# Moving the third gate product and two ScalarE steps in a state-space and quantised FFN layer

## The chip, the cores and the metric

The kernel runs on the 8 cores of one Trainium2 chip as one program. Each core computes half a sequence of one of four batch entries, and no core waits for another. The metric is the device time of the slowest core in microseconds, lower is better.

## The reference, cut to what matters

The input is `(4, 512, 512)`. One layer is a pre-normalised selective state-space block and a pre-normalised FFN with 4-bit weights, each with a residual.

```python
proj = layernorm(x) @ W_in.T;  x, gate = proj[..., :1024], proj[..., 1024:]
x  = silu(causal_conv4(x) + conv_b)
ts, B, C = rms(split(x @ W_x.T, (32, 16, 16)))
dt = softplus(ts @ W_dt.T + b_dt)
state = state * exp(dt * A) + (dt * x) * B        # for each token; 1024 channels, 16 states
y = sum_n(state * C) + x * D
y = y * silu(gate)
x1 = x0 + y @ W_out.T
out = x1 + ffn(layernorm(x1))                     # GPTQ weights dequantised in the kernel
```

## The kernel before

A core owns 256 tokens (`OWN`) and recomputes the 256 tokens ahead of them (`HIST`), so that it can form the state with which its own tokens begin. Cores that own the first half of a sequence get zeros as their history. The 1024 channels are 8 tiles of 128 (`d`, 0 to 7).

The state at the start of the own tokens is not scanned but summed: each history token adds dt u B times the exponential of minus the summed later dt. A history "unit" `h` is half of a 128-token block; a tile has four (`2 * HB`). For a unit TensorE makes the exponents (`arguments(h)`, L721: two matmuls, each recorded as two, that use 32 rows of the array each), ScalarE takes the exponential in PSUM (`exponentials(h)`, L1051), VectorE multiplies by the turned dt u (`weighted(h)`, L1310, result `e_hist`), and TensorE contracts with B (`contract(d, tb)`, L737). After two contractions come a copy (L1070), a small product (L745) and a copy that give the carry; GpSimd adds it to the input of the scan (`enter`, L1567), and VectorE's scan of a group of four states (`scan_group(s)`, L1322) may begin. There are 32 such groups, four for each channel tile, and the later tiles' history work is spread over them.

Ahead of the units stands `tail_sums(d)` (L1300, VectorE), the reversed running sum of dt, and `turn_gain(d)` (L697, TensorE, two transposes), whose result ScalarE copies (`copy_turned(d)`, L1040).

The gate half of the input projection is eight products `gate(m)` (L649: four matmuls of 128x256 in fp32, eight records), each copied out of PSUM by ScalarE (`gate_raw(m)`, L983). Gates 0 to 3 are made ahead of the first group, the others later.

Every engine runs a list of its own in the order written; a wait blocks all that stands behind it. The banks matter here: `gate_p[2]` is bank 2, `arguments(2)` writes banks 2 and 3, `arguments(0)` banks 0 and 1, and `arguments(1)` and `arguments(3)` share banks 4 and 5. So `arguments(2)` waits for the third gate copy (`g_raw` 3) and for B to have been taken from bank 3, and `arguments(3)` for two finished `weighted` (`weighted_done` 2).

TensorE's list around the change is: `gate(1)`, the first dt product (L664, L665), the second (L657), four transposes of B and C (L680), `gate(2)`, `arguments(0)`, `turn_gain(0)`, `arguments(1)`, `arguments(2)`, `gate(3)`, `arguments(3)`, `contract(0, 0)`, `turn_gain(1)`, `arguments(4)`, `contract(0, 1)`, `turn_carry(0)`.

ScalarE's is: softplus of the second tile (L1012, L1017, L1019), `gate_raw(2)`, `copy_turned(0)`, `exponentials(0)`, a logarithm of the first tile (L1105), `exponentials(1)`, a logarithm of the second tile (L1109), `exponentials(2)`, `gate_raw(3)`, `exponentials(3)`, `copy_turned(1)`, `decays(0)` (L1064).

VectorE's is: `tail_sums(0)`, the product dt u (L393), B placed in `b_pad` (L1339, L1344), three short steps of softplus (L1353, L1371, L1373), `weighted(0)`, a dt step (L1377), `weighted(1)`, `weighted(2)`, `weighted(3)`, `tail_sums(1)`, `scan_group(0)`.

Of the kernel before, what the change touches and what calls it, by code (L numbers as in the profile page):

```python
# [117 lines left out]
def build(nc, x, live_in, w_in, conv_w, conv_b, w_x, w_dt, a_log, d_skip, group_mean, w_out,  # L118
# [55 lines left out]
    with ExitStack() as ctx:  # L174
# [178 lines left out]
        def by_vector(h):  # L353

            return h - sum(1 for pooled in POOLED if pooled < h)

        def weights_of(h):

            d, j = divmod(h, 2 * HB)
            tb, half = divmod(j, 2)  # L360
            by_block = dtu_t[:, d % RT, tb, 2 * BLK * half:2 * BLK * (half + 1)].rearrange(
                "p (r x) -> p r x", r=2).unsqueeze(2).broadcast_to([P, 2, NS, BLK])
            return e_hist[h // 2 % RE][:, 2 * half:2 * half + 2], by_block

        def args_of(h):

            return {0: state[0], 2: state[1], 4: state[1]}.get(h, args_p)
# [92 lines left out]
        def packed(i):  # L460
            _, _, _, kk, nn = units[i]
            slot = i % RQ
            return q[0:kk, slot, 0:nn] if slot < RQ_FIRST else q_late[0:kk, slot - RQ_FIRST, 0:nn]

        with nc.Block() as block:
# [129 lines left out]
            def _(pe):  # L595
# [39 lines left out]
                def gate(m):  # L635
                    j = DT + m
                    pe.wait_ge(w_in_s[j % RAW], 16 * (j // RAW + 1))
                    if m == 0:
                        pe.wait_ge(own_done, KH)
                    if m < 2:  # L640
                        pe.wait_ge(taps_done, DT - 2 + m)
                    elif m == 2:
                        pe.wait_ge(taps_done, DT)
                    elif m == 3:
                        pe.wait_ge(first_soft, RELU_O)
                    else:
                        pe.wait_ge(soft_done, LN * (GATE_TILES[m - LATE_GATES] - 1) + RELU)
                    for k in range(KH):
                        last = pe.matmul(gate_p[m][:, 0:OWN], wraw[:, j % RAW, k, :], xt_own[:, k, :],  # L649
                                         start=(k == 0), stop=(k == KH - 1))  # L650
                    last.then_inc(gate_done, 1)
# [28 lines left out]
                    last = pe.transpose(tp_b[:, 2 * NS * t:2 * NS * (t + 1)], normed[R:SF, P * t:P * (t + 1)],  # L680
                                        ident[R:SF, R:SF])
                last.then_inc(bt_made, 1)
                gate(2)

                def turn_gain(d):

                    pe.wait_ge(dtuh_done, d + 1)
                    if d == 0:
                        pe.wait_ge(first_soft, RELU_H)
                    elif d == 1:  # L690
                        pe.wait_ge(g_raw, 4)
                    elif d in GATE_TILES:
                        pe.wait_ge(g_raw, d + 2)
                    else:
                        pe.wait_ge(soft_done, LN * (d - 1) + RELU)
                    for t in range(HB):
                        last = pe.transpose(tp_dtu[d][:, P * t:P * (t + 1)], dtu_h[:, d % 2, P * t:P * (t + 1)],  # L697
                                            ident[:, :])
                    last.then_inc(tdtu_made, 1)

                def arguments(h):

                    d, j = divmod(h, 2 * HB)
                    tb, half = divmod(j, 2)
                    pe.wait_ge(tail_done, d + 1)
                    pe.wait_ge(diag_a_done, d + 1)
                    if h == 0:
                        pe.wait_ge(g_raw, 2)
                        pe.wait_ge(feat_done, 1)
                    elif h == 1:  # L710
                        pe.wait_ge(soft_done, RELU)
                    elif h == 2:
                        pe.wait_ge(b_placed, BT)
                        pe.wait_ge(g_raw, 3)
                    elif h - 1 in POOLED:
                        pe.wait_ge(exp_done, h)
                    else:
                        pe.wait_ge(weighted_done, {3: 2, 4: 3, 5: 4}.get(h, by_vector(h)))
                    for i in range(2):
                        r = slice(BLK * (2 * half + i), BLK * (2 * half + i + 1))  # L720
                        last = pe.matmul(args_of(h)[:, 512 * i:512 * (i + 1)], tail_dt[r, d % 2, P * tb:P * (tb + 1)],  # L721
                                         a_diag[r, d].rearrange("p n x -> p (n x)"), start=True, stop=True)
                    last.then_inc(args_done, 1)
# [71 lines left out]
                arguments(0)  # L795
                turn_gain(0)
                arguments(1)
                arguments(2)
                gate(3)
                arguments(3)  # L800
# [132 lines left out]
            def _(act):  # L933
# [47 lines left out]
                def gate_raw(m):  # L981
                    act.wait_ge(gate_done, m + 1)
                    act.activation(g[:, m, :], gate_p[m][:, 0:OWN], ACT.Copy).then_inc(g_raw, 1)  # L983
# [23 lines left out]
                def softplus_parts(d):  # L1007

                    act.wait_ge(dtp_done, d + 2)
                    if d >= 2:  # L1010
                        act.wait_ge(sum_step, 3 * (d - 2) + 1)
                    act.activation(expo[:, :], dtp[d][:, :], ACT.Abs).then_inc(soft_done, 1)  # L1012
                    if d >= 3:
                        act.wait_ge(tail_done, d - 2)
                        act.wait_ge(dtuh_done, d - 2)
                        act.wait_ge(dtuo_done, d - 2)
                    act.activation(dt[:, d % 3, :], dtp[d][:, :], ACT.Relu).then_inc(soft_done, 1)  # L1017
                    act.wait_ge(soft_done, LN * (d - 1) + ABS)
                    act.activation(expo[:, :], expo[:, :], ACT.Exp, scale=-1.0).then_inc(soft_done, 1)  # L1019
# [14 lines left out]
                def copy_turned(d):  # L1034
                    act.wait_ge(tdtu_made, d + 1)
                    if d >= RT:
                        act.wait_ge(weighted_done, by_vector(2 * HB * (d - RT + 1)))
                        if 2 * HB * (d - RT) + 1 in POOLED:
                            act.wait_ge(pool_weighted, POOLED.index(2 * HB * (d - RT) + 1) + 1)
                    act.activation(dtu_t[:, d % RT].rearrange("p b c -> p (b c)"), tp_dtu[d],  # L1040
                                   ACT.Copy).then_inc(tdtu_done, 1)

                def exponentials(h):

                    act.wait_ge(args_done, h + 1)
                    made = args_of(h)
                    if h in POOLED:
                        act.wait_ge(contracted, (h // 2 - RE) // HB + 1)
                        made = weights_of(h)[0]
                    source = args_of(h).rearrange("p (r n x) -> p r n x", r=2, n=NS) if h in POOLED else args_of(h)  # L1050
                    act.activation(made, source, ACT.Exp).then_inc(exp_done, 1)  # L1051
# [46 lines left out]
                act.activation(first_e[:, o], first_e[:, o], ACT.Exp, scale=-1.0).then_inc(first_soft, 1)  # L1098
                act.activation(dt[:, 0, o], dtp_first[1], ACT.Relu).then_inc(first_soft, 1)
                softplus_parts(1)  # L1100
                gate_raw(2)
                copy_turned(0)
                exponentials(0)
                act.wait_ge(first_step, W_O)
                act.activation(ln_one[:, o], first_w[:, o], ACT.Ln).then_inc(first_soft, 1)  # L1105
                exponentials(1)
                act.wait_ge(less_made, 1)
                act.wait_ge(dt_done, 1)
                act.activation(ln_one[:, :], less_one[:, :], ACT.Ln, bias=one[:, 0:1]).then_inc(soft_done, LN - EXP)  # L1109
# [101 lines left out]
            def _(dve):  # L1211
# [196 lines left out]
                def nibbles(i):  # L1408
                    _, _, _, kk, _ = units[i]
                    dve.wait_ge(q_in[i % RQ], 16 * (i // RQ + 1))  # L1410
                    dve.tensor_scalar(packed(i), packed(i), shift[0:kk, 0:1], 15, ALU.logical_shift_right,
                                      ALU.bitwise_and).then_inc(nib_done, 1)
# [274 lines left out]
```

## Time and profile before

| | us |
|---|---|
| median of the runs (2 runs) | 313.27 (313.07 to 313.47) |
| profiled execution, device time | 312.18 |
| its span on the slowest core (core 6) | 310.4 |
| spans of the eight cores | 301.7 to 310.4 |

| engine | busy us | share of the span |
|---|---|---|
| TensorE matmul | 277.4 | 89% |
| VectorE | 251.3 | 81% |
| GpSimd | 223.5 | 72% |
| ScalarE | 197.6 | 64% |

The page of the slowest core gives busy times over the whole span; the stretch that the change touches lies between 53 and 72 us of it. The times of the rows below count from each core's own start. TensorE's clock is given as the granted share of 2.4 GHz: 1.00 is 2.4 GHz and 0.50 is 1.2 GHz.

### The profile page before, as it was taken

To read this page: it belongs to the slowest core of one execution; us is meant where nothing else is said; L and a number is where in the kernel's file an instruction comes from. 1 tells how busy PE (TensorE), PEld (TensorE's weight loads), DVE (VectorE), ACT (ScalarE), POOL (GpSimd) and SP (SyncE) were. 2 spreads that over 40 slices of the span, in tenths; PEclk is the share of its full clock that TensorE was granted. 3 is DMA by queue.
4 is the path that set the end of the run, shared out by engine and by line. 5 is a ranking of instruction groups with operands and counts; after the bars stand their busy time and mean duration, and the time that the engine had idled before them with its cause. 6 is when DMAs were issued, how large, how long until landed. Compare 5 with 4: busy or idle time off the path is not lost.

```text
span 310.4 us, 4885 instructions; the slowest of 8 cores (301.7 to 310.4 us)
## 1 busy us (share of the span) xinstructions
PE 277.4 (89%) x1631; PEld 188.8 (61%) x1631; DVE 251.3 (81%) x301; ACT 197.6 (64%) x409; POOL 223.5 (72%) x213
## 2 busy tenths in 40 slices
PE   6789998877988899898998979799999789999994
PEld 2368764432654476564755546457655578999993
DVE  3696787938879888989979699698988799998832
ACT  4577567855898669778498995738824445444421
POOL 2497762366885878999889999875623679999740
PEclk9999999975699899999798997959999999999998
DMA  5973313599100000000000000004015344454001
GB/s 97 281 184 103 102 26 94 119 281 372 46 2 0 0 3 0 2 1 0 2 1 3 0 0 2 0 2 135 4 34 161 113 137 143 130 147 122 30 0 68
DMA packets 12321, 22.88 MB, mean 74 GB/s; under 512 B 2413, under 2 KB 3925, under 8 KB 12168
## 3 DMA queue, kind: packets, MB, share of 16 engines
q1 hardware_dynamic: 12296, 22.57, 25.9%
q8 instruction: 13, 0.21, 0.3%
q14 instruction: 12, 0.10, 0.1%
HBM read 21.60 MB, written 0.96 MB: 73 GB/s over the span
## 4 chain that ended last, share of the span: by engine, by line
PE 48%; POOL 17%; DVE 13%; issue 10%; ACT 7%; DMA 2%; SPq 1%; POOLq 0%; DVEq 0%; ACTq 0%
PE bank L760 10%; PE bank L51 7%; PE bank L53 7%; PE bank L52 7%; POOL gain L1551 7%; PE bank L721 5%; PE bank L770 4%; PE bank L737 3%; POOL e_hist L1559 3%; DVE e_hist L1310 3%; DMA x_raw<-x 2%; DVE bank L1322 2%; PE bank L792 2%; POOL a_diag L1505 1%; ACT bank L1064 1%
## 5 line engine op out<-in xcount | busy, mean ns | idle before, releaser
L1322 DVE TENSOR_TENSOR_SCAN bank<-bank,gain 128x1024 f32<-128x1024 f32 x32 | 73.3, 2291 | 18.5 <-ACT bank L1064 12.5
L1551 POOL TENSOR_TENSOR gain<-dtu_o,bb 128x1024 f32<-128x1024 f32 x32 | 75.5, 2368 | 4.3 <-DVE bank L1322 4.2
L760 PE MATMUL bank<-prod,ident 128*128 128x256 f32 x244 | 67.8, 425 | 0.0
L760 PEld LDWEIGHTS bank<-prod,ident 128*128 128x128 f32 x244 | 49.5, 209 | 23.6 <-issue 11.0
L1064 ACT ACTIVATE bank<-dt,a_neg 128x255 f32<-128x255 f32 x128 | 52.9, 462 | 0.0
L721 PE MATMUL bank<-a_diag,tail_dt 32*128 32x512 f32 x128 | 38.8, 700 | 11.2 <-DVE e_hist L1310 9.5
L1332 DVE TENSOR_TENSOR prod<-bank,cc 128x1024 f32<-128x1024 f32 x32 | 38.9, 1217 | 1.1
L1310 DVE TENSOR_TENSOR e_hist<-bank,dtu_t 128x1024 f32<-128x1024 f32 x27 | 32.7, 1215 | 5.7 <-ACT bank L1051 5.0
L1051 ACT ACTIVATE bank<-bank 128x1024 f32<-128x1024 f32 x27 | 27.2, 1009 | 14.5 <-PE bank L721 14.5
L1615 POOL TENSOR_TENSOR wg_lo<-q,wg_hi 128x512 fp32r<-128x512 f32 (+1 forms) x14 | 17.4, 1253 | 10.9 <-ACT wg_hi L1172 10.8
L51 PE MATMUL bank<-xt_hi,wg_hi 128*128 128x256 f32 (+1 forms) x88 | 24.9, 283 | 0.0
L53 PE MATMUL bank<-xt_hi,wg_lo 128*128 128x256 f32 (+1 forms) x88 | 24.8, 282 | 0.0
L52 PE MATMUL bank<-xt_lo,wg_hi 128*128 128x256 f32 (+1 forms) x88 | 24.8, 282 | 0.0
L721 PEld LDWEIGHTS bank<-a_diag,tail_dt 32*128 32x128 f32 x128 | 10.4, 199 | 23.4 <-issue 21.1
L1250 DVE SCALAR_TENSOR_TENSOR xc<-bank,cw,xc 128x509 f32<-128x509 f32 (+2 forms) x24 | 18.0, 749 | 6.5 <-ACT xc L976 5.7
L373 POOL TENSOR_TENSOR dt<-dt,expo 128x512 f32<-128x512 f32 x7 | 8.9, 1265 | 14.5 <-ACT expo L1019 14.5
L737 PEld LDWEIGHTS bank<-e_hist,b_pad 128*32 128x32 f32 x512 | 14.5, 117 | 6.9 <-issue 4.2
L737 PE MATMUL bank<-e_hist,b_pad 128*32 128x128 f32 x512 | 17.3, 290 | 1.0 <-ACT dtu_t L1040 1.0
L51 PEld LDWEIGHTS bank<-xt_hi,wg_hi 128*128 128x128 f32 (+1 forms) x88 | 16.5, 188 | 1.3 <-issue 0.7
L1172 ACT ACTIVATE wg_hi<-q 128x512 fp32r<-128x512 f32 (+1 forms) x14 | 8.3, 593 | 13.8 <-DVE q L1428 13.8
L52 PEld LDWEIGHTS bank<-xt_lo,wg_hi 128*128 128x128 f32 (+1 forms) x88 | 16.5, 188 | 0.8
L649 PE MATMUL bank<-xt_own,wraw 128*128 128x256 f32 x64 | 16.8, 409 | 0.0
(206 smaller groups left out, 609.7 us busy)
## 6 DMA issues: line engine op xcount, KB each, us to landing
wraw<-w_in SPq DMA_DIRECT2D x16, 256.0 KB, 4.1
q<-qw_gu SPq DMA_DIRECT2D x12, 256.0 KB, 4.1
bb<-bc_scratch SPq DMA_DIRECT2D x4, 512.0 KB, 8.4
cc<-bc_scratch SPq DMA_DIRECT2D x4, 512.0 KB, 12.9
wo<-w_out SPq DMA_DIRECT2D x1, 2048.0 KB, 18.9
q_late<-qw_gu SPq DMA_DIRECT2D x8, 256.0 KB, 3.5
q_late<-qw_d SPq DMA_DIRECT2D x6, 256.0 KB, 3.6
x_raw<-x SPq DMA_DIRECT2D x4, 256.0 KB, 6.4
```

The lines of the kernel that those rows point to most:

```text
L51: pe.matmul(out, hi_l, hi_r, start=start, stop=False, **kw)
L52: pe.matmul(out, hi_l, lo_r, start=False, stop=False, **kw)
L53: return pe.matmul(out, lo_l, hi_r, start=False, stop=stop, **kw)
L721: last = pe.matmul(args_of(h)[:, 512 * i:512 * (i + 1)], tail_dt[r, d % 2, P * tb:P * (tb + 1)], a_diag[r, d].rearrange("p n x -> p (n x)" ...
L737: last = pe.matmul(carry_tp[BLK * c:BLK * (c + 1), :], b_pad[:, tb, n, :], e_hist[(HB * d + tb) % RE][:, :, n, :], start=(tb == 0 and j == 0),
L760: last = pe.matmul(yp, ident[:, :], prod[:, s % RP, n, :], start=False, stop=(g4 == NG4 - 1 and n == count - 1))
L1051: act.activation(made, source, ACT.Exp).then_inc(exp_done, 1)
L1064: done = act.activation(by_state[:, n, 1:], dt[:, d % 3, HIST + 1:], ACT.Exp, scale=a_neg[:, d, 4 * g4 + n:4 * g4 + n + 1])
L1310: dve.tensor_tensor(product, args_of(h).rearrange("p (r n x) -> p r n x", r=2, n=NS), by_block, ALU.mult).then_inc(weighted_done, 1)
L1322: dve.tensor_tensor_scan(state[s % 2], state[s % 2], gain[:, s % RG].rearrange("p n t -> p (n t)"), 0.0, ALU.mult, ALU.add).then_inc(h_don ...
L1332: dve.tensor_tensor(prod[:, s % RP].rearrange("p n t -> p (n t)"), state[s % 2], cc[:, 4 * g4:4 * g4 + 4, :].rearrange("p n t -> p (n t)") ...
L1551: pool.tensor_tensor(gain[:, s % RG], dtu_o[:, d % 2:d % 2 + 1, :].broadcast_to([P, 4, OWN]), bb[:, 4 * g4:4 * g4 + 4, :], ALU.mult).then_ ...
```

## The change

TensorE makes `gate(2)` behind `arguments(1)` and ahead of `arguments(2)`, no longer ahead of `arguments(0)`. ScalarE takes `exponentials(0)` ahead of `copy_turned(0)`, and copies the third gate (`gate_raw(2)`) behind `exponentials(1)`. The number and shape of the instructions, the waits inside each step and all other lists stay as they are.

```diff
@@ TensorE
                 last.then_inc(bt_made, 1)
-                gate(2)
 
                 def turn_gain(d):
...
                 arguments(0)
                 turn_gain(0)
                 arguments(1)
+                gate(2)
                 arguments(2)
                 gate(3)
                 arguments(3)
@@ ScalarE
                 softplus_parts(1)
-                gate_raw(2)
+                exponentials(0)
                 copy_turned(0)
-                exponentials(0)
                 act.wait_ge(first_step, W_O)
                 act.activation(ln_one[:, o], first_w[:, o], ACT.Ln).then_inc(first_soft, 1)
                 exponentials(1)
+                gate_raw(2)
                 act.wait_ge(less_made, 1)
```

## Rows read from the trace of the kernel before

**Rows 1.** Spans of the cores, with their mean granted clock.
```profile
core 0: 309.4 us, clock 0.939
core 6: 310.4 us, clock 0.935
core 7: 310.0 us, clock 0.934
```

**Rows 2.** Chain of waits, core 6, 45 to 90 us: start, duration, work.
```profile
59.93 1.23 DVE e_hist L1310
61.29 1.14 PE bank L721 x4
...
63.50 1.22 DVE e_hist L1310
...
65.37 1.99 PE bank L721 x4
67.36 1.91 PE bank L737 x32
```

**Rows 3.** Timeline, core 6, TensorE: start, duration, line, tiles, count, [idle before <-releaser].
```profile
53.49 1.99 PE L649 MATMUL bank<-xt_own,wraw 128*128 128x256 f32 x8
...
55.56 1.13 PE L721 MATMUL bank<-a_diag,tail_dt 32*128 32x512 f32 x4
...
56.62 0.44 PE L697 MATMUL bank<-ident,dtu_h 128*128 128x128 f32 x2
...
56.99 1.14 PE L721 MATMUL bank<-a_diag,tail_dt 32*128 32x512 f32 x8
...
58.06 1.99 PE L649 MATMUL bank<-xt_own,wraw 128*128 128x256 f32 x8
...
62.35 1.08 PE L737 MATMUL bank<-e_hist,b_pad 128*32 128x128 f32 x32
```

**Rows 4.** Timeline, core 6, ScalarE and VectorE around the change.
```profile
54.83 0.68 DVE L1300 TENSOR_TENSOR_SCAN tail_dt<-one,dt 128x256 f32<-128x256 f32 x1
...
55.72 0.39 ACT L983 ACTIVATE g<-bank 128x256 f32<-128x256 f32 x1
...
57.38 1.02 ACT L1051 ACTIVATE bank<-bank 128x1024 f32<-128x1024 f32 x1
...
58.46 1.22 DVE L1310 TENSOR_TENSOR e_hist<-bank,dtu_t 128x1024 f32<-128x1024 f32 x1
...
60.13 0.72 ACT L1109 ACTIVATE ln_one<-less_one,one 128x512 f32<-128x512 f32 x1 [0.50 <-DVE dt L1377]
...
71.26 2.30 DVE L1322 TENSOR_TENSOR_SCAN bank<-bank,gain 128x1024 f32<-128x1024 f32 x1 [5.94 <-POOL gain L1567]
```

**Rows 5.** Timeline, core 0, TensorE, 50 to 64 us.
```profile
50.83 0.59 PE L665 MATMUL bank<-ts,wd 33*128 33x255 f32 x2
...
52.57 2.95 PE L649 MATMUL bank<-xt_own,wraw 128*128 128x256 f32 x8
55.45 2.07 PE L721 MATMUL bank<-a_diag,tail_dt 32*128 32x512 f32 x4
57.45 0.69 PE L697 MATMUL bank<-ident,dtu_h 128*128 128x128 f32 x2
58.07 2.09 PE L721 MATMUL bank<-a_diag,tail_dt 32*128 32x512 f32 x8
60.09 3.76 PE L649 MATMUL bank<-xt_own,wraw 128*128 128x256 f32 x8
63.78 1.13 PE L721 MATMUL bank<-a_diag,tail_dt 32*128 32x512 f32 x4
```

**Rows 6.** Busy by stretch, core 0: stretch, length, five engines, granted clock, DMA share.
```profile
53.00:58.00 5.00, 5.00 (x14) 2.27 (x12) 4.49 (x13) 2.30 (x6) 1.55 (x2) 0.55 0.47 111
```

**Rows 7.** Busy by stretch, core 6, same columns.
```profile
53.00:58.00 5.00, 4.92 (x27) 2.57 (x26) 4.78 (x14) 3.92 (x10) 1.26 (x1) 1.00 0.19 36
65.00:70.00 5.00, 4.23 (x38) 2.18 (x38) 0.32 (x1) 2.15 (x5) 2.46 (x1) 0.55 0.99 308
```

## The prediction, made before the changed kernel was run

> **What bounds the kernel now.** I read the spans of the cores first [rows 1]. The slowest are core 6 (310.4 us), core 7 (310.0) and core 0 (309.4), so a step has to be good for these, and all three are under 0.94 in mean granted clock. Then I read the chain of waits of core 6 over the stretch with the edits [rows 2]. The reader is to see one file of work that leads to the first scan: the second `weighted` at 59.93, `arguments(3)` at 61.29 as soon as it ends, its exponential, the fourth `weighted` at 63.50, `tail_sums(1)`, `arguments(4)` at 65.37, and the second contraction at 67.36. The first scan then begins at 71.26 after 5.94 us in which VectorE had nothing to do but wait for the carry [rows 4]. So whatever delays `arguments(3)` delays the first scan, one for one.
>
> From that scan the rest is a fixed train of 32 groups: 310.4 - 71.26 = 239.1 us to the end on core 6 [rows 1, 4]. I count a later first scan in full.
>
> **What the old place of the gate costs.** `gate(2)` runs from 53.49 to 55.48 [rows 3]. `arguments(0)` behind it needs `tail_sums(0)`, which runs to 54.83 + 0.68 = 55.51 [rows 4], and starts at 55.56 [rows 3]. The gate product fills time in which TensorE would wait anyway: taking it out frees 0. On core 0, where the same gate takes 2.95 us and ends at 55.52 [rows 5], it may hold up the first unit by somewhat under 1 us; that is my upper bound for the gain at this place.
>
> **What ScalarE's order gains.** `exponentials(0)` runs from 57.38 for 1.02 us, behind the copy of the turned dt u. In the new order it can start when `arguments(0)` ends, 55.56 + 1.13 = 56.7, about 0.7 us earlier. But its user, the first `weighted`, stands in VectorE's list behind softplus and B steps: its row at 58.46 has no idle time before it [rows 4], and the exponential was ready at 58.40. Gain 0 to 0.1 us; I take 0. With the first `weighted` unmoved, the second is unmoved too (59.93, [rows 2]).
>
> **What the new place costs at an unchanged clock.** All on core 6.
> `arguments(1)` starts at 56.99 and ends near 58.1. Now the eight records of units 1 and 2 take 1.14 us together, where four of unit 0 take 1.13 [rows 3]: the two units use different rows of the array and run on top of each other, so the second is free today. Then `gate(2)`, 1.99: 60.1. ScalarE must copy it (0.39, [rows 4]) before `arguments(2)` may overwrite the bank: 60.5. `arguments(2)` alone: 1.13, to 61.6. `gate(3)`, which stands behind it and today ends at 60.05 [rows 3] well ahead of need: 1.99, to 63.6. Only then `arguments(3)`, which today starts at 61.29. Added work 1.99 + 0.39 + 1.13 = 3.5 us, less the 1.24 us that TensorE idles today between 60.05 and 61.29, is 2.3 us. Bounds: below, 1.4 if the earlier start that core 0 could get held everywhere; above, 2.5 if each wait costs a further 0.1.
>
> Behind the copy of the gate there now wait, on ScalarE, the logarithm of the second tile (60.13 today, [rows 4]) and `exponentials(2)`. The logarithm is 0.3 us later; GpSimd's dt steps wait for it, but their results are used after `weighted(3)`, which is itself 2.3 later. `exponentials(2)` waits for `arguments(2)` and starts at about 61.7, and the third `weighted` still ends before `arguments(3)` would. No DMA waits for the third gate (the loads wait for gates 0 and 1), so no transfer moves. These edits cost nothing of their own.
>
> The Trainium skill, page "TensorE: Matmul & The Clock Gate", section "Part 3: Packing small matmuls — row/col tiling", says that matmuls on distinct row groups run at once. It speaks against this change, since a full-array gate product between the two units ends that overlap; the trace agrees (1.14 us for eight records, 1.13 for four, [rows 3]).
>
> **What it does to TensorE's clock.** This is the larger term and the less certain. Today seven of eight cores keep 1.00 in 53 to 58 us (core 6, [rows 7]) with `gate(2)` in its place. Core 0 does not: it is granted 0.55 there [rows 6]. What TensorE did before that fall was the short dt products on 33 rows (50.83 and its neighbours) and the first part of `gate(2)`, whose eight records take 2.95 us instead of 1.99 [rows 5]. After the change that stretch holds on every core even less: small dt products, transposes, about 2.0 us of idling (53.56 to 55.56), then 32-row units and two transposes, until the gate comes at 58.1. I expect all cores to fall to 1.2 GHz there, as core 0 does.
>
> The price is read off core 0 against core 6 [rows 3, 5]: a unit takes 2.07 for 1.13 (+0.94), the two transposes 0.69 for 0.44 (+0.25), a gate product 3.76 for 1.99 (+1.77). On core 0 the clock came back at the end of one gate product at the low clock (the unit at 63.78 takes 1.13, [rows 5]). So: unit 0 +0.94, transposes +0.25, unit 1 +0.95, `gate(2)` +1.77, then the full clock: +3.9. All of it is on the path, for TensorE has no idle time left before `arguments(3)`. Sum 2.3 + 3.9 = 6.2 us.
>
> Against it stands a gain. On core 6 today the clock is low in 65 to 70 us (0.55, [rows 7]): `arguments(4)` takes 1.99 and the second contraction 1.91 [rows 2], where they take 1.13 and 1.08 at the full clock [rows 3]. With two gate products done right ahead of them the clock may still be up: -0.86 - 0.83 = -1.7. I can't say on which cores, so I take a bit over half, -1.0. Forecast +5.2 us, own range +4 to +6.5.
>
> **Standing of the sum.** The profiled execution took 312.18 with a span of 310.4; the median is 313.27, 0.35% above it. Adding 5.2 to the median gives 318.5.
>
> **The rivals.**
> A. *The list alone.* The clock does not fall at 53 to 58 and the change costs only the 2.3 us: 315.6. For it: the idle stretch is short, and seven cores held the clock there. Against: core 0 fell with TensorE busy throughout (5.00 of 5.00 us, [rows 6]), so it is the kind of work and not idling alone. The Trainium skill, same page, section "Why this matters for your kernels", ties a fall to longer idle gaps between bursts; by that rule the fall would not come here and A would hold. Core 0's row speaks against it. Chance 0.20.
> B. *Low clock through both gates.* If one gate product, now cut off from `gate(3)` by the copy and a 32-row unit, is not enough to bring the clock back, then unit 2 (+0.94) and `gate(3)` (+1.77) are slow too: 6.2 + 2.7 = 8.9, less up to 1 for the later stretch: +8 to +8.9, 321.5. For it: core 0 stayed low from the middle of its `gate(2)` through three units, up to 60 us at least [rows 5]. Chance 0.17.
> C. *Not slower: the late gates hold the clock up.* TensorE's only dense stretch before the first scan moves from 53 towards 65 us. If the early fall doesn't come and the later one goes, then -1.7 before the first scan and as much as -1.9 behind it (two more units at 0.94 each, if they run at the low clock too) stand against +2.3: -1.3, or 312.0. It decides if the early stretch keeps 1.00 and the later one rises from 0.55 to 1.00. Against: the first half contradicts core 0. Chance 0.10.
> D. *The change does nothing.* Were `arguments(3)` bound by more than VectorE's second `weighted`, or were the first scan bound by something not in the chain (the loads of C, GpSimd's first gain), the delay would be covered: 313.3, at most +1. Against: the chain is unbroken from 59.93 to the scan. Chance 0.07.
> Forecast (list and early fall, one gate to recover): 0.46.
>
> **How the numbers follow.** Predicted: 318.5. The slowest of eight cores counts, each with its clock falling at its own moment, which makes a mean gain unlikely and the range wide. A, the forecast and B up to 322.5 are inside the range; below it falls C and part of D, above it the worst of B: 312.8 to 322.5. A change of 2% is about what a measurement of this kernel can tell: 307.0 and 319.5. Slower by more: nearly all of B and a quarter or more of the forecast, 0.30. Faster by more: only C at several times its price, 0.02. Within 2%: 0.68.
>
> **What the profile would show.** Right: `arguments(0)` still starts right behind `tail_sums(0)`; the first two `weighted` at their old times or later, never 0.3 us earlier; units 1 and 2 no longer on top of each other; `arguments(3)` starts when `gate(3)` ends, without idle time before it; granted clock near 0.5 in some part of 54 to 62 us on most cores; first scan of core 6 near 76.5. Wrong: the clock stays 1.00 from 53 to 62 (then A or C), `arguments(3)` still waits for `weighted`, or the train of 32 groups becomes shorter by as much as the first scan is later.

## The result, and the profile after

The changed kernel takes 320.88 us (median of 11 runs, 318.09 to 324.81) against 313.36 for the kernel before beside it. The ratio is 1.0239, with a 95% interval of 1.0196 to 1.0281: 7.5 us, or 2.4%, slower. Forecast were 318.5 us and a shift of 5.2, with a range of 312.8 to 322.5. Medians here are over all executions of a kernel; ratios leave the disturbed ones out.

The spans of the cores in the profiled execution (some of the eight) answer to [rows 1]:

```profile
core 0: 319.6 us, clock 0.905
...
core 4: 308.0 us, clock 0.952
core 5: 316.6 us, clock 0.930
core 6: 315.7 us, clock 0.930
core 7: 314.6 us, clock 0.930
```

Seven cores are at 308.0 to 316.6, and core 0 alone is at 319.6. So there are two things to explain: what all cores pay, and what core 0 pays on top.

**What all cores pay.** The timeline of core 6 of the changed kernel, TensorE with the two running sums, the gate copy and the first scan, answers to [rows 3] and [rows 4] (start, duration, engine, line, then the wait ahead of it; the lines of `turn_gain`, `arguments` and `contract` are one lower than before):

```profile
53.81 0.69 DVE L1300 TENSOR_TENSOR_SCAN tail_dt<-one,dt 128x256 f32<-128x256 f32 x1
...
54.55 2.08 PE L720 MATMUL bank<-a_diag,tail_dt 32*128 32x512 f32 x4 [2.01 <-DVE tail_dt L1300]
...
56.56 0.69 PE L696 MATMUL bank<-ident,dtu_h 128*128 128x128 f32 x2
...
57.18 2.08 PE L720 MATMUL bank<-a_diag,tail_dt 32*128 32x512 f32 x4
...
58.08 1.23 DVE L1310 TENSOR_TENSOR e_hist<-bank,dtu_t 128x1024 f32<-128x1024 f32 x1 [0.55 <-ACT dtu_t L1040]
...
59.19 3.78 PE L649 MATMUL bank<-xt_own,wraw 128*128 128x256 f32 x8
...
63.00 0.38 ACT L983 ACTIVATE g<-bank 128x256 f32<-128x256 f32 x1 [2.69 <-PE bank L649]
...
63.53 1.13 PE L720 MATMUL bank<-a_diag,tail_dt 32*128 32x512 f32 x4 [0.56 <-ACT g L983]
...
64.59 1.99 PE L649 MATMUL bank<-xt_own,wraw 128*128 128x256 f32 x8
...
66.51 1.13 PE L720 MATMUL bank<-a_diag,tail_dt 32*128 32x512 f32 x4
...
69.87 1.02 DVE L1300 TENSOR_TENSOR_SCAN tail_dt<-one,dt 128x256 f32<-128x256 f32 x1
...
70.95 1.13 PE L720 MATMUL bank<-a_diag,tail_dt 32*128 32x512 f32 x4 [1.92 <-DVE tail_dt L1300]
...
74.90 2.30 DVE L1322 TENSOR_TENSOR_SCAN bank<-bank,gain 128x1024 f32<-128x1024 f32 x1 [4.01 <-POOL gain L1567]
```

Cores begin this stage at slightly different times, so I measure from the end of the first running sum (55.51 before, 54.50 here). `arguments(3)` starts 12.01 us behind it (66.51) where it was 5.78 (61.29, [rows 2]): 6.2 us later. Its list is as laid out in the forecast: unit 1 alone, the gate product, the wait for the gate copy, unit 2 alone, the second gate product, and then unit 3 with no wait ahead of it. The first unit, the transposes, unit 1 and the first gate run at the low clock (2.08, 0.69, 2.08, 3.78); everything behind them is at the full clock. `arguments(4)` is at the full clock too, where it was low before (1.99 at 65.37, [rows 2]). The first scan is therefore 20.40 us behind the sum, where it was 71.26 - 55.51 = 15.75: 4.65 later.

**What core 0 pays on top.** The same view of core 0:

```profile
54.84 2.07 PE L720 MATMUL bank<-a_diag,tail_dt 32*128 32x512 f32 x4 [2.01 <-DVE tail_dt L1300]
...
59.47 3.78 PE L649 MATMUL bank<-xt_own,wraw 128*128 128x256 f32 x8
...
63.82 2.08 PE L720 MATMUL bank<-a_diag,tail_dt 32*128 32x512 f32 x4 [0.56 <-ACT g L983]
...
65.83 3.78 PE L649 MATMUL bank<-xt_own,wraw 128*128 128x256 f32 x8
...
69.54 2.08 PE L720 MATMUL bank<-a_diag,tail_dt 32*128 32x512 f32 x4
...
74.58 2.08 PE L720 MATMUL bank<-a_diag,tail_dt 32*128 32x512 f32 x4 [0.48 <-DVE tail_dt L1300]
76.58 1.94 PE L736 MATMUL bank<-e_hist,b_pad 128*32 128x128 f32 x32
...
80.55 2.30 DVE L1322 TENSOR_TENSOR_SCAN bank<-bank,gain 128x1024 f32<-128x1024 f32 x1 [6.03 <-POOL gain L1567]
```

Here one gate product does not bring the clock back. Both take 3.78, and the second contraction at 76.58 is still slow. The first scan is 25.76 us behind the first sum (54.79). The granted clock by stretch, core 6 and then core 0 (the clock is the third number from the end):

```profile
53.00:58.00 5.00, 3.45 (x8) 1.29 (x10) 4.40 (x13) 3.15 (x8) 1.65 (x2) 0.50 0.51 141
58.00:62.00 4.00, 4.00 (x11) 2.28 (x8) 2.78 (x3) 1.29 (x2) 0.34 (x1) 0.50 0.98 323
62.00:65.00 3.00, 2.44 (x9) 0.96 (x8) 0.00 (x0) 1.30 (x3) 0.85 (x2) 0.80 1.03 273
65.00:70.00 5.00, 4.03 (x46) 2.37 (x44) 2.50 (x3) 3.04 (x7) 4.71 (x5) 1.00 1.04 296
```

```profile
62.00:65.00 3.00, 2.44 (x7) 0.98 (x6) 0.00 (x0) 0.99 (x2) 0.64 (x1) 0.50 1.00 234
65.00:70.00 5.00, 5.00 (x14) 2.99 (x12) 1.23 (x1) 1.36 (x2) 4.64 (x6) 0.50 1.03 324
```

On core 6 the stretch 53 to 58 fell from 1.00 [rows 7] to 0.50; all eight cores are at 0.50 to 0.79 there, and at 0.50 from 58 to 62.

To compare kernels I take two lengths from each core's trace: the first scan's start less the end of the first running sum ("head"), and the span less the first scan's start ("train"). The best head seen in the old list is 13.8 us and the best train about 233.5.

| kernel | device us | ratio to before | head, min / median / max of 8 cores | train, median |
|---|---|---|---|---|
| before | 313.36 | 1 | 13.8 / 14.8 / 18.7 | 234.8 |
| changed | 320.88 | 1.024 (1.020 to 1.028) | 20.0 / 20.4 / 25.8 | 237.9 |
| dummy gate | 315.71 | 1.015 (1.008 to 1.022) | 16.5 / 18.0 / 18.3 | 240.1 |
| thin gate | 316.13 | 1.016 (1.008 to 1.024) | 17.8 / 19.4 / 19.4 | 236.0 |
| exponentials first | 313.26 | 0.995 (0.991 to 0.999) | 13.8 / 14.6 / 15.5 | 233.6 |
| copy late | 315.46 | 1.000 (0.995 to 1.005) | 16.9 / 19.4 / 20.0 | 233.5 |
| pair kept | 317.02 | 1.013 (1.005 to 1.021) | 19.4 / 20.2 / 22.4 | 239.8 |
| changed, again | 321.88 | none taken | 19.5 / 20.4 / 22.2 | 240.2 |
| fill at two places | 313.84 | 1.001 (0.995 to 1.007) | 13.8 / 13.8 / 15.3 | 239.2 |
| fill at one place | 313.41 | 0.996 (0.990 to 1.002) | 13.8 / 13.8 / 15.3 | 236.0 |
| **fill, with tiles** | **307.95** | **0.982 (0.976 to 0.987)** | 13.8 / 13.8 / 15.3 | 234.8 |
| fill from tile 4 | 312.20 | 0.986 (0.979 to 0.992) | 13.8 / 14.6 / 15.3 | 235.2 |
| list alone, filled | 313.65 | 0.996 (0.993 to 0.999) | 16.5 / 16.5 / 18.0 | 235.2 |
| changed, filled | 321.69 | 1.027 (1.018 to 1.035) | 19.7 / 20.4 / 24.7 | 235.2 |

### The profile page after: what moved, and what is told of

Same layout as the page of the kernel before. It is cut to its first block, busy times and chain, and to the rows that moved or that the text cites. A ratio compares the mean times of both kernels' runs of the same rounds, so it can differ in the third digit from the quotient of the medians.

```text
span 319.6 us, 4885 instructions; the slowest of 8 cores (308.0 to 319.6 us)
## 1 busy us (share of the span) xinstructions
PE 286.7 (90%) x1631; PEld 192.8 (60%) x1631; DVE 251.1 (79%) x301; ACT 197.8 (62%) x409; POOL 223.1 (70%) x213
## 4 chain that ended last, share of the span: by engine, by line
PE 51%; POOL 17%; DVE 11%; issue 10%; ACT 6%; DMA 2%; SPq 1%; POOLq 0%; DVEq 0%; ACTq 0%
PE bank L759 10%; PE bank L720 7%; PE bank L51 7%; PE bank L53 6%; PE bank L52 6%; POOL gain L1551 6%; PE bank L769 4%; PE bank L736 3%; POOL e_hist L1559 3%; PE bank L649 2%; DVE e_hist L1310 2%; DVE bank L1322 2%; DMA gi<-g_idx 2%; PE bank L791 2%; POOL a_diag L1505 1%
## 5 line engine op out<-in xcount | busy, mean ns | idle before, releaser
L720 PE MATMUL bank<-a_diag,tail_dt 32*128 32x512 f32 x128 | 43.7, 762 | 11.2 <-DVE e_hist L1310 8.2
L720 PEld LDWEIGHTS bank<-a_diag,tail_dt 32*128 32x128 f32 x128 | 11.6, 215 | 24.5 <-issue 21.4
L1615 POOL TENSOR_TENSOR wg_lo<-q,wg_hi 128x512 fp32r<-128x512 f32 (+1 forms) x14 | 17.3, 1249 | 10.9 <-ACT wg_hi L1172 10.8
L649 PE MATMUL bank<-xt_own,wraw 128*128 128x256 f32 x64 | 20.5, 477 | 0.0
L649 PEld LDWEIGHTS bank<-xt_own,wraw 128*128 128x128 f32 x64 | 14.7, 237 | 7.2 <-issue 4.6
L736 PE MATMUL bank<-e_hist,b_pad 128*32 128x128 f32 x512 | 18.1, 298 | 1.0 <-ACT dtu_t L1040 1.0
L1567 POOL TENSOR_TENSOR gain<-gain,carry 128x4 f32<-128x4 f32 x32 | 6.4, 202 | 16.3 <-ACT carry L1076 15.4
L51 PEld LDWEIGHTS bank<-xt_hi,wg_hi 128*128 128x128 f32 (+1 forms) x88 | 16.5, 187 | 1.3 <-issue 0.7
```

Source lines behind the costliest of these rows:

```text
L51: pe.matmul(out, hi_l, hi_r, start=start, stop=False, **kw)
L736: last = pe.matmul(carry_tp[BLK * c:BLK * (c + 1), :], b_pad[:, tb, n, :], e_hist[(HB * d + tb) % RE][:, :, n, :], start=(tb == 0 and j == 0),
```

## The experiments

### The two terms apart

**Dummy gate: the changed list with the old density.**

```diff
 (changed kernel)
                 last.then_inc(bt_made, 1)
+                pe.wait_ge(taps_done, DT)
+                pe.wait_ge(w_in_s[(DT + 2) % RAW], 16 * ((DT + 2) // RAW + 1))
+                for k in range(KH):
+                    pe.matmul(gate_p[2][:, 0:OWN], wraw[:, (DT + 2) % RAW, k, :], xt_own[:, k, :],
+                              start=(k == 0), stop=(k == KH - 1))
```

> The changed kernel, plus a dummy copy of the third gate product (same four matmuls, result overwritten later, nobody waits for it) at the old place, so that TensorE's dense work at 53 to 55 us is as before. It parts the two terms of the prediction. Theory (list plus clock): with the dense work back, the granted clock stays 1.00 in 53 to 58 us on most cores, and what is left is the list alone: first scan later than before by about 2.3 us, device time about 315.5 to 317 against 313.3 before and 320.9 for the change. Rival (the list alone makes the loss, the clock fall costs nothing on the path): first scan and time as in the changed kernel, 320 to 321. Rival (clock alone): back to 313.3.

Measured: 315.71, where the same list without the dummy takes 320.88. Two microseconds of useless matmuls make the kernel 5.2 us faster by these medians, and by 0.9% or 2.8 us if the two ratios to the kernel before (1.024 and 1.015) are compared. The clock of 53 to 58 us is 1.00 on seven cores again. Core 3, which kept the full clock until its first scan, shows the list's own cost:

```profile
55.38 1.13 PE L725 MATMUL bank<-a_diag,tail_dt 32*128 32x512 f32 x4
56.44 1.99 PE L649 MATMUL bank<-xt_own,wraw 128*128 128x256 f32 x8
58.99 1.13 PE L725 MATMUL bank<-a_diag,tail_dt 32*128 32x512 f32 x4 [0.56 <-ACT g L988]
60.05 1.99 PE L649 MATMUL bank<-xt_own,wraw 128*128 128x256 f32 x8
61.98 1.13 PE L725 MATMUL bank<-a_diag,tail_dt 32*128 32x512 f32 x4
```

The wait for the gate copy is 0.56 of idle time where 0.39 was reckoned, and unit 3 starts 61.98 - 53.90 = 8.08 behind the first sum, 2.3 more than on core 6 before (5.78). The head is 16.46, 2.6 above the best 13.8. The other 0.3 is the second running sum, which took 1.01 instead of 0.68 (see the thin gate). The list term is 2.3 at unit 3, as forecast (8.07 to 8.09 on seven cores), and 2.6 at the first scan; the rival "clock alone" is out, and so is "the list alone". The median head of 18.0 holds more than the list: on most of the other cores the clock fell again at `arguments(4)` or the contraction behind it, at 66 to 70 us.

**Thin gate: the old list with less density.**

```diff
 (kernel before, gate(2) only)
-                    for k in range(KH):
+                    for k in range(KH - 1, KH):
```

Three quarters of the third gate's work is left out, so the kernel no longer computes the layer.

> The kernel before, in its old order, but the third gate product does only one of its four matmuls (three quarters of its work is left out), so TensorE idles about 1.5 us there as in the changed kernel. It shows the clock term alone. Theory: the clock falls to 0.50 in 53 to 58 us on most cores though nothing was moved; units 0 to 2, the transposes and the fourth gate product are slow (+0.94 +0.25 +0.95 +1.77, less the 1.24 us of idle time ahead of the fourth unit): first scan about +2.7 us, time 315.5 to 317. Rival (fall comes from something else than the missing dense work): clock 1.00 there, time 313.3 or a little less.

Measured: 316.13, slower than before by 1.6% (ratio 1.016, 1.008 to 1.024) with less work and nothing moved; the plain medians, 316.13 and 313.69, are 0.8% apart. The clock of 53 to 58 us is 0.50 to 0.82 on all cores. Core 4, with GpSimd's row beside VectorE's:

```profile
57.47 2.09 PE L722 MATMUL bank<-a_diag,tail_dt 32*128 32x512 f32 x8
59.49 2.50 PE L650 MATMUL bank<-xt_own,wraw 128*128 128x256 f32 x8
```

```profile
65.31 2.34 POOL L1552 TENSOR_TENSOR gain<-dtu_o,bb 128x1024 f32<-128x1024 f32 x1
65.35 2.84 DVE L1301 TENSOR_TENSOR_SCAN tail_dt<-one,dt 128x256 f32<-128x256 f32 x1
```

The fall needs no moved instruction, only the missing dense work: that is shown. The device time is inside the expectation, but the head rose by 4.6 to a median of 19.4, not by 2.7. Unit 3 starts 7.22 to 8.42 behind the first sum, where seven cores had 5.8 before: the low clock costs 1.4 to 2.6 up to there. The second fence names most of the rest: the second running sum, 0.68 us long at other places, takes 2.84 when it starts together with GpSimd's first gain. In this kernel it took 1.63 to 2.84 on all cores. How much of it meets that gain depends on where the delay of the units puts it: it takes 1.0 in the changed kernel and 2.1 with the pair kept (below). The Trainium skill, page "GPSIMD Engine Reference", section "1. Specifications", says that GpSimd's SBUF interfaces are shared with VectorE and contended by VectorE instructions with two SBUF inputs; this scan has two, and the trace agrees (2.84 against 0.68).

### Parts of the change

**Exponentials first** (kernel before; `exponentials(0)` ahead of `copy_turned(0)`, `gate_raw(2)` left ahead of both).

> The kernel before with one edit: ScalarE takes the first history exponentials ahead of its copy of the turned dt u; gate product and gate copy stay where they were. Theory: VectorE's first weighted product is bound by VectorE's own list, so it starts within 0.1 us of before and the time is the same, 313.3 within 0.5. Rival (the exponentials are what the first weighted product waits for): it starts up to 0.7 us earlier, and the first scan too, 312.6.

Measured: 313.26, ratio 0.995; best head 13.82, as before. Core 1:

```profile
55.69 1.01 ACT L1051 ACTIVATE bank<-bank 128x1024 f32<-128x1024 f32 x1 [0.62 <-PE bank L721]
...
57.09 0.42 DVE L1373 TENSOR_SCALAR less_one<-expo 128x512 f32<-128x512 f32 x1
...
57.42 1.22 DVE L1310 TENSOR_TENSOR e_hist<-bank,dtu_t 128x1024 f32<-128x1024 f32 x1
```

The exponential is ready at 56.70, 0.72 before VectorE comes to it, with no idle time ahead of the product: the earlier start is real and unused. The product starts 57.42 - 54.46 = 2.96 behind the first sum, where it was 2.95 before. The interval lies just under 1. But this place did not move, and in this execution no core had the early fall that core 0 shows in [rows 6] (1.00 on all eight in 53 to 58 us), so I don't put it to the edit.

**Copy late** (kernel before; ScalarE's whole half of the change, TensorE's list untouched).

> The kernel before with ScalarE's half of the change only: exponentials first, and the third gate copied behind the second exponentials; TensorE's list is the old one, with the gate product at 53 us. Theory: clock as before at 53 to 58 us; the third unit now waits for the late copy (about 59.8 instead of 57.0), so it no longer runs on top of the second, the fourth gate product and the fourth unit follow: fourth unit at about 62.8 instead of 61.3, +1.5 us, time about 314.8. Rival (the copy's place is free): 313.3.

Measured: ratio 1.000, median 315.46 over all executions; as a time this is not decided. The trace says more than the time. Core 5:

```profile
60.11 1.13 PE L721 MATMUL bank<-a_diag,tail_dt 32*128 32x512 f32 x4 [1.58 <-ACT g L983]
...
61.17 3.15 PE L649 MATMUL bank<-xt_own,wraw 128*128 128x256 f32 x8
```

Unit 2 waits for the late copy as expected, but the 1.58 us of idling that it opens is followed by a new fall of the clock (3.15 for a gate product), and no core's head is under 16.9, 3.0 above the best. Four cores (0, 1, 6 and 7) had in addition fallen early, to 0.66 to 0.68 in 53 to 58 us, although TensorE's list is the old one; their heads are 19.7 to 20.0, so the median of 19.4 is not the edit's alone. Six of eight trains were at about the best 233.5 in this execution, which gave part of it back. I had priced the wait and not the clock.

**Pair kept** (changed kernel; the third gate in bank 6 and behind unit 2, the fourth gate waits for its copy, unit 2 no longer does).

```diff
-        gate_p = [bank[3], bank[1], bank[2], bank[6], ...
+        gate_p = [bank[3], bank[1], bank[6], bank[6], ...
                 arguments(1)
-                gate(2)
                 arguments(2)
+                gate(2)
                 gate(3)
```

> The changed kernel, with the third gate product in bank 6 and behind the third unit: units 1 and 2 run on top of each other again and no unit waits for the gate copy, only the fourth gate product does (same bank). Both gates still stand ahead of the fourth unit, and nothing dense stands at 53 us. Theory: the list term shrinks from 2.3 to about 1.2 us (1.99 + 0.4 - 1.24), the clock term stays: falls on all cores at 53 to 57 us, about 1 to 2 us better than the change, 318.5 to 320. Rival (the lost overlap and the copy are the real cost): nearly all comes back, 314.

Measured: 317.02, a little better than expected; the rival (314) is out. Units 1 and 2 overlap again: on core 4 their eight records take 2.09 us at the low clock, where four take 2.08 in the changed kernel. The Trainium skill, page "TensorE: Matmul & The Clock Gate", section "Part 3: Packing small matmuls — row/col tiling", says that matmuls on distinct row groups run at once, and this trace agrees. The clock is below 1.00 on every core in 53 to 62 us.

Up to unit 3 the edit gave back more than the forecast: unit 3 starts 8.56 to 10.94 behind the first sum, with a median of 9.7, where the changed kernel has 12.0. Core 2, at 0.50 through the whole stretch, has the 10.9 that the two terms give (5.8 + 1.2 + 3.9); on five others the third gate product took 2.35 to 2.71 us and not 3.78. The head has a median of 20.2 all the same. The second running sum meets GpSimd's gain, here on core 4, and takes 2.1 on all cores:

```profile
67.01 2.35 POOL L1551 TENSOR_TENSOR gain<-dtu_o,bb 128x1024 f32<-128x1024 f32 x1
...
67.80 2.12 DVE L1300 TENSOR_TENSOR_SCAN tail_dt<-one,dt 128x256 f32<-128x256 f32 x1
```

And `arguments(4)` takes 1.39 to 2.08 on six cores, where the changed kernel has 1.13 on seven. So this run shows that the overlap and the copy are not the whole loss; it doesn't show how little they are worth, as what they gave back was lost again behind unit 3.

### Which core sets the time

**Changed, again** (no edit), for eight more cores.

> The changed kernel once more, unedited, for another trace of eight cores. In the first one the core that set the time (core 0) kept the low clock through both gate products and started its first scan 25.8 us after the first running sum, where the others did at 20.0 to 20.4. Theory: the fall at 53 to 57 us is there on all eight cores again; most cores get the clock back after one gate product (first scan 20.0 to 20.4 us after the first running sum), and now and then one or two don't (22 to 26), which is then among the slowest cores. Rival (core 0 was a chance of one execution): none above 20.5 and the slowest core is slow by its later part alone.

Measured: heads of 19.5 to 20.4 on six cores and 22.2 on two, both of which had the low clock into the second gate (3.20 and 3.14 for it, 1.99 or 2.00 on the others). They are the two slowest cores (317.0 and 317.2). With "changed, filled" below, 5 of 24 cores in three executions are over 22, and in each execution the slowest core is one of them. That core 0 was an accident of one execution is out. Without the cores over 22 the slowest span would be 316.6, 316.1 and 314.0 in the three executions, in place of 319.6, 317.2 and 319.8.

**Fillers.** Each filler is a full-array matmul that nobody reads, put where TensorE waits anyway. The second group, of five, is in "fill at two places" only:

```diff
+                def filler(n, to):
+                    for _ in range(n):
+                        pe.matmul(to[:, 0:OWN], ident[:, :], u[:, 0, 0:OWN], start=True, stop=True)
...
                 turn_gain(1)
+                pe.wait_ge(weighted_done, 3)
+                filler(3, bank[2])
                 arguments(4)
...
                 dt_product(2)
+                filler(5, bank[6])
```

> The kernel before, plus only the three dummy full-array matmuls ahead of the fifth unit (in the 1.6 us in which TensorE waits for the second running sum). Theory: the clock no longer falls at 64 to 67 us, only later at 70 to 72 on all cores: first scan of the slower cores earlier by 1 to 1.7 us, time 311.5 to 312.5. Rival: no change of the slowest core, 313.3, because the fall at 70 us takes it all back.

> The kernel before, plus dummy full-array matmuls in TensorE's idle time: three (about 1.5 us) ahead of the fifth unit, five (about 2.5 us) ahead of the sixth slot's units, where TensorE waits for VectorE. Theory (the clock falls for lack of dense work, and that costs time on the path): the low clock of 65 to 82 us goes away or gets shorter on most cores, first scan up to 1.7 us earlier and first groups closer: 309 to 311.5 against 313.3. Rival (the fillers themselves delay the units behind them, where the clock is low already): first scan later by up to 1.5 us, 314 or more.

Measured: 313.41 and 313.84, no change that can be told, though the heads are at the best 13.8 on six of eight cores in both and the fall at 65 us is gone. (The other two cores, at 15.3, are those whose clock fell early, to 0.66 to 0.69 in 53 to 58 us.) With five more fillers the clock is 1.00 on seven of eight cores from 70 to 75 us too, and in the one execution profiled the trains are longer (239.2). The theory's clock came true and its time did not, so the slowest core is set further back. The trains differ by steps of one size. On core 6 before, TensorE and the scans at one of them:

```profile
145.04 0.44 PE L697 MATMUL bank<-ident,dtu_h 128*128 128x128 f32 x2 [0.86 <-POOL dtu_h L393]
...
146.79 3.20 PE L760 MATMUL bank<-prod,ident 128*128 128x256 f32 x8
...
149.92 2.37 PE L737 MATMUL bank<-e_hist,b_pad 128*32 128x128 f32 x64
...
151.08 2.29 DVE L1322 TENSOR_TENSOR_SCAN bank<-bank,gain 128x1024 f32<-128x1024 f32 x1
...
157.30 2.30 DVE L1322 TENSOR_TENSOR_SCAN bank<-bank,gain 128x1024 f32<-128x1024 f32 x1 [2.60 <-ACT bank L1064]
```

TensorE waits 0.86 for the turned gain of the next tile; then the clock falls, eight sums take 3.20 for 1.99, the contraction is late, and the step between two scans is 6.22 us where cores 2 to 5 have 4.60. These four cores have the same wait and keep the clock, so the wait alone does not make the fall. Core 2:

```profile
142.05 0.44 PE L697 MATMUL bank<-ident,dtu_h 128*128 128x128 f32 x2 [0.86 <-POOL dtu_h L393]
...
143.80 1.99 PE L760 MATMUL bank<-prod,ident 128*128 128x256 f32 x8
```

A core of this execution collects none to three such losses of about 1.6 us, and some smaller ones.

**Fill, with tiles**: the filler ahead of unit 4 and two more ahead of the turned gain of each of the tiles 3 to 7, where that wait is. The transposes overwrite what the fillers write.

```diff
                         pe.wait_ge(soft_done, LN * (d - 1) + RELU)
+                    if d >= 3:
+                        filler(2, tp_dtu[d])
+                    pe.wait_ge(dtuh_done, d + 1)
                     for t in range(HB):
```

> The kernel before, plus dummy full-array matmuls where TensorE waits: three ahead of the fifth history unit and two ahead of the turned gain of each of the channel tiles 3 to 7 (they write the bank that the transposes overwrite). Theory: the cores differ because the clock falls behind the wait ahead of those transposes and makes one contraction slow, 1.6 us each time; with the fillers the first scan is 13.8 us after the first running sum on all cores and the part behind it near 233.5 us on all cores: slowest core 303 to 306, device time 305 to 308 against 313.5 (faster by 2%). Rival (the fillers delay the units behind them by as much): 313 or more.

Measured: 307.95 against 314.11 beside it, ratio 0.982 (0.976 to 0.987), the fastest kernel here. The eight sums and the contraction at the same place on core 6:

```profile
145.03 1.99 PE L767 MATMUL bank<-prod,ident 128*128 128x256 f32 x8
146.96 1.95 PE L744 MATMUL bank<-e_hist,b_pad 128*32 128x128 f32 x64
```

The step into the seventeenth group is 4.6 on every core, all trains are 234.5 to 235.2, and the slowest core is at 306.1. Three heads are 15.3: on those cores the clock fell early, ahead of all fillers (0.66 in 53 to 58 us). The train's 1.0 to 1.7 above the best is mostly tile 3, where the fillers themselves lengthen one step from 5.25 to 6.09. Leaving out those two:

> The kernel before with the fillers of the best version, but none at channel tile 3, where they made the step between groups 6 and 7 longer on all cores (6.09 us against 5.25). Theory: that step is back to 5.25 on the cores whose clock holds there, and some cores lose 1.6 us there instead as before: cores on average 0.5 us faster than with all fillers, slowest core about the same: 307 to 308.5 against 313.7 for the kernel before. Rival (tile 3 needs its fillers too): slowest core 1 us or more slower, 309 to 310.

Measured: ratio 0.986 (0.979 to 0.992), not better. The step is 5.18 on seven cores, as hoped, but a later one, into the twenty-fifth group, is 5.46 on them where it was 4.60, so their trains are 235.0 to 235.5 as before; the eighth core lost more at tile 3 (train 237.7). The expectation named the gain and not what it met.

**The change within a held clock.** The filled kernel with the change's order, once with the dummy gate product and once without:

> The changed kernel with a dummy gate product at the old place and the same fillers as in the kernel with filled tiles, so that the clock is held at the full level in both lists. The two kernels differ by the order of the change alone (and the second gate product's work). Theory: the list term is 2.3 to 2.6 us at the full clock, so this kernel is slower than the one with filled tiles by 2 to 3 us, and its first scan comes 16.1 to 16.5 us after the first running sum on all cores. Rival (the order costs nothing once the clock is held): equal times.

> The changed kernel with the fillers of the best version (ahead of the fifth unit and ahead of the turned gains of tiles 3 to 7) but no dummy gate product at the old place: the later part is held, the early fall is not. Theory: against the filled kernel before (307.9) both terms of the change are left, list 2.6 and early clock fall about 3.9, on most cores (first scan 20.0 to 20.4 us after the first running sum), more on a core that stays low through both gates: 315 to 317; against the list-alone kernel (313.7, held clock) 2 to 3 slower. Rival (the change's loss came from its later part falling out of step): 311 or less.

Measured: 313.65 and 321.69, against 307.95 for the filled kernel. The heads are as expected on most cores: 16.5 on six for the list alone and 18.0 on two, whose clock fell early (0.66 and 0.78 in 53 to 58 us); without the dummy 19.7 to 20.4 on six, and 23.4 and 24.7 on the other two. The device times are above the expectation in both. In the list-alone kernel three cores have trains of 239.1 to 239.4, the others 235: the fillers were laid for the old timing and missed a step. Without the dummy the slowest core is again one that stayed low through both gates, as its two gate-sized rows show (core 6):

```profile
60.56 3.78 PE L649 MATMUL bank<-xt_own,wraw 128*128 128x256 f32 x8
...
66.92 3.78 PE L649 MATMUL bank<-xt_own,wraw 128*128 128x256 f32 x8
```

## Why the prediction was right, and where not

- **The old place frees nothing: right.** `arguments(0)` starts right behind the first running sum in both kernels (55.51 to 55.56, 54.50 to 54.55). The up to 1 us that core 0 might have gained is there and was lost again in what followed.
- **The exponentials gain nothing: right.** On the seven cores that had kept the clock the first `weighted` is not earlier; in the changed kernel it is 3.07 to 3.58 behind the sum (2.95 before), as the copy of the turned dt u now comes late at the low clock. Only core 0, low in both kernels, has it earlier (3.58 for 4.92). Exponentials first alone: 0.995, same place.
- **The list term: right.** 2.3 reckoned, 2.3 measured at unit 3 and 2.6 at the first scan. Two small parts were off: the gate copy costs 0.56 and not 0.39, as the wait around it counts, and the second running sum meets the end of GpSimd's gain and takes 1.0 for 0.7. The forecast said that the logarithm's later place costs nothing of its own; GpSimd waits 5.74 us for it on core 6, its gain comes later, and 0.3 is the price. It also had the third `weighted` end before `arguments(3)`: it ends 0.46 behind the start (66.97 on core 6), at no cost, as only two are waited for.
- **The early fall of the clock: right,** on all cores of three executions, and shown to come from the missing dense work by adding it (dummy gate, -5.2 us by medians) and by taking it away (thin gate, ratio 1.016). In five executions without the full product ahead of the first unit all 40 cores are at 0.91 or lower in 53 to 58 us; in nine with it 19 of 72 are below 0.9. So the product makes the fall much rarer and does not rule it out, and both edits change TensorE's idle time together with its work: which of the two counts, they can't tell. At unit 3 of core 6 both terms together were reckoned at 6.2 and measured at 6.2.
- **The gain against it: right in kind.** `arguments(4)` and the second contraction ran at the full clock, and core 6 got 1.6 of its 6.2 back before the first scan; -1.0 was put in. Its first scan is at 74.90, not near 76.5; 1.0 of the difference is that the core began this stage 1.0 earlier.
- **"Then the full clock" after one gate product: wrong for the core that counts.** Most of the 2.3 us between the forecast shift of 5.2 and the measured 7.5 hangs on this step. It holds for 19 of 24 cores, with a median head of 20.4, 5.6 over the median before. Rival B had the mechanism and a chance of 0.17 only; its price of 2.7 for unit 2 and `gate(3)` is what core 0 pays at unit 3 (14.75 behind the first sum for 12.01 on core 6). That chance was meant for the time, but the time is that of the slowest of eight cores: if one core in five stays low (5 of 24 here), most executions have one. In eight of the thirteen executions whose clocks are on record a core has a mean clock of 0.905 or less, as core 0 here, and these took 320.88 to 324.81 us; the other five took 318.09 to 319.46. Whether those cores too were low through both gates is likely, not shown. In the first execution that core's head was 25.8, against 18.7 for the longest before: 7.0 more.
- **"A later first scan counts in full": only on average.** Trains are 233.4 to 240.9 with and without the change. The kernel with the late copy had a median head 4.6 longer and a ratio of 1.000; the fillers had the best heads and no gain until the trains were mended.
- **The rule on idle gaps.** The traces show the fall on every core of three executions with 2.0 us as the longest idle time of TensorE ahead of it. The Trainium skill, page "TensorE: Matmul & The Clock Gate", section "Why this matters for your kernels", ties a fall in the middle of a kernel to longer idle gaps between bursts; by that rule the clock would have held here, and rival A with its 315.6 us. The measurement decides.

What stays open is what singles out the cores that need two gates, and those that fall early with the product in place: I saw which did, not why. The sorting of trains at 233.5 or 240 by kernel (six of eight at the best with the late copy, six at 239 or more with the dummy gate) is also seen and not explained.

## What to carry to other kernels

Matmuls that fill a wait on TensorE may do more than their own work: before moving dense work out of one, price the small matmuls behind it at the low clock, and try a dummy in its place. Where the slowest of several cores is the metric, a bad case with a chance of one in five on a core is the likely case of the program. A few full-array matmuls that nobody reads, put where TensorE waits anyway and ahead of the work that the path needs, took 1.8% off this kernel, once they stood at the waits that recur.

## What was not expected of the hardware

- Useless work made kernels faster: about 2 us of dummy products gave 5.2 us back (by medians), and thirteen fillers gave about 6 (314.11 to 307.95).
- A VectorE running sum of 256 columns takes 0.68 us alone and up to 2.84 when GpSimd's multiply of 1024 columns starts with it. Wherever it begins inside that multiply, it ends 0.54 to 0.56 us behind the multiply's end: 68.19 and 67.65 in the thin gate (core 4), 69.92 and 69.36 with the pair kept (core 4), 70.89 and 70.35 in the changed kernel (core 6). So it looks as if it mostly waits the multiply out.
- The clock fell behind a wait of 0.86 us in the train, on four of eight cores, and behind one of 1.58 in the kernel with the late copy; with two short matmuls more in the first of these waits it did not fall there on any core.
- Holding the clock up in one stretch (70 to 85 us) went with longer trains, 239.2 against 236.0, in one execution each. No run tells why, or whether it would be so again.
